# Value products of two heads in 128x64 tiles, projections in 128x64 halves, softmax sums from sums of two steps

## The edit

A value product of one head becomes a 128x64 tile, without the column of ones, and the two heads of a pair take the left and the right half of the array. The softmax sums come from products of a tile of ones, 128x64, again one half for each head. On the diagonal that product reads the exponentials of its own step. In the full steps VectorE first adds the exponentials of two neighbouring steps, and one pair of products reads their sum. Each projection product of windows 0 to 7 is made as two products of 64 columns of weights, in the two halves of the array. The result now lies on 128 partitions, so GpSimd multiplies it in one instruction, and it moves the sums and the reciprocals with two transfers each where there was one. The estimates behind the fill table change too. In the diff, `sum(...)` and `[...]` stand for text that is the same on both sides. Not shown are the renaming of some semaphores, the `memset` of the ones, which moves from GpSimd to VectorE, and the counts that follow from the two transfers.

```diff
 def pe_us(w, s):
-    cols = {2: 0, 3: 512 + 384}.get(i, 512 - step_of(w, (s - 2) % steps_of(w))[3])
-    return 0.12 + (512 - step_of(w, (s + 1) % steps_of(w))[3]) / 2400 + 2 * cols / 2400
+    _, j, _, u0 = step_of(w, (s - 2) % steps_of(w))
+    cols = {2: 0, 3: 2 * (512 + 384)}.get(i, 2 * (512 - u0) if j < 4 else 512 * (1 + j % 2))
+    return 0.21 + (512 - step_of(w, (s + 1) % steps_of(w))[3]) / 2400 + cols / 2400
...
+def pairs_of():
+    n, out = 0, []
+    for w in range(NT):
+        for s in range(steps_of(w)):
+            i = step_of(w, s)[1]
+            n += i >= 4 and i % 2
+            out.append(n)
+    return out
+PAIRS = pairs_of()
...
-        left -= 0.4 * (i < 4) + 1.25 * (i == 1) + 0.75 * sum(...)
+        left -= 0.4 * (i < 4) + 1.25 * (i == 1) + 0.72 * (i >= 4 and i % 2) + 0.75 * sum(...)
...
-        arb = [sb(ph, f"arb{i}", [64, 1024], F32) for i in range(2)]
+        arb = [sb(ph, f"arb{i}", [128, 512], F32) for i in range(2)]
+        aes = [sb(ph, f"aes{i}", [128, 1024], BF16) for i in range(2)]
...
+    def ones():
+        return av[0][:, 4096:4160]
...
 def fill_pe(pe, w):
+        def product(ps, left, right, first, last):
+            if not 0 <= w < NT:
+                return pe.matmul(ps, left, right, start=first, stop=last)
+            for c in (0, 64):
+                x = pe.matmul(ps[c:c + 64, :], left[:, c:c + 64], right, start=first, stop=last, tile_position=(0, c))
+            return x
...
-                    x = pe.matmul(ps, awqk[...], alnt[...], start=dk == 0, stop=dk == 7)
+                    x = product(ps, awqk[...], alnt[...], dk == 0, dk == 7)
...
 def attend(w, s):
             for hh in range(2):
-                x = pe.matmul(PB[4 + hh][0:65, u0:512],
-                              vt[:, (sc % 4) * 1040 + (2 * p + hh) * 65:(sc % 4) * 1040 + (2 * p + hh + 1) * 65],
-                              ae[n % 4][:, hh * 512 + u0:(hh + 1) * 512], start=i == 0, stop=last)
+                c = (sc % 4) * 1024 + (2 * p + hh) * 64
+                x = pe.matmul(PB[4][64 * hh:64 * hh + 64, u0:512], vt[:, c:c + 64],
+                              ae[n % 4][:, hh * 512 + u0:(hh + 1) * 512], start=i == 0, stop=last,
+                              tile_position=(0, 64 * hh))
+            if i < 4:
+                for hh in range(2):
+                    x = pe.matmul(PB[5][64 * hh:64 * hh + 64, u0:512], ones(),
+                                  ae[n % 4][:, hh * 512 + u0:(hh + 1) * 512], start=i == 0, stop=last,
+                                  tile_position=(0, 64 * hh))
             x.then_inc(AS["av_done"], 1)
+            if i >= 4 and i % 2:
+                k = PAIRS[n] - 1
+                pe.wait_ge(AS["es_made"], k + 1)
+                for hh in range(2):
+                    x = pe.matmul(PB[5][64 * hh:64 * hh + 64, :], ones(), aes[k % 2][:, hh * 512:(hh + 1) * 512],
+                                  start=False, stop=last, tile_position=(0, 64 * hh))
+                x.then_inc(AS["es_used"], 1)
...
 def att_act(a):
                     a.wait_ge(AS["av_done"], n - 3)
+                    if PAIRS[n - 3 - n % 2]:
+                        a.wait_ge(AS["es_made"], PAIRS[n - 3 - n % 2])
...
 def att_dve(v, st):
             elif kind == "v":
-                v.tensor_copy(av[t % 5].ap().rearrange("p (a c) -> p a c", c=65)[:, a * 16 + b * 8:a * 16 + b * 8 + 8, 0:64],
-                              ps.rearrange("p (a c) -> p a c", c=64)).then_inc(AS["f_out"], 1)
+                c = a * 1024 + b * 512
+                v.tensor_copy(av[t % 5][:, c:c + 512], ps).then_inc(AS["f_out"], 1)
...
 def u_copy(n):
-            v.tensor_copy(au[n % 2][0:65, :], PW[2][0:65, :]).then_inc(AS["u_out"], 1)
+            if PAIRS[end - 1]:
+                v.wait_ge(AS["es_used"], PAIRS[end - 1])
...
+            v.tensor_copy(au[n % 2][:], PW[2][:]).then_inc(AS["u_out"], 1)
+        def pair_sum(n):
+            k = PAIRS[n] - 1
+            v.wait_ge(AS["e_done"], n + 1)
+            if k >= 2:
+                v.wait_ge(AS["es_used"], k - 1)
+            v.tensor_tensor(aes[k % 2][:], ae[(n - 1) % 4][:], ae[n % 4][:], OP.add).then_inc(AS["es_made"], 1)
...
+                if i >= 4 and i % 2:
+                    pair_sum(n)
...
 def att_pool(g):
-            for hh in range(2):
-                g.tensor_tensor(att_of(w)[hh * 64:hh * 64 + 64, p * TOK:(p + 1) * TOK],
-                                au[n % 2][0:64, hh * 512:(hh + 1) * 512], arb[n % 2][:, hh * 512:(hh + 1) * 512],
-                                OP.mult).then_inc(AS["att"], 1)
-                g.wait_ge(AS["att"], 2 * n + hh + 1)
+            g.tensor_tensor(att_of(w)[:, p * TOK:(p + 1) * TOK], au[n % 2][:, 0:512], arb[n % 2][:], OP.mult
+                            ).then_inc(AS["att"], 1)
+            g.wait_ge(AS["att"], n + 1)
...
-            g.dma_start(out=a_den[n % 2][:], in_=au[n % 2][64:65, :].rearrange("o (p c) -> o p c", c=8)
-                        ).then_inc(AS["den_in"], 16)
+            for hh in range(2):
+                g.dma_start(out=a_den[n % 2][64 * hh:64 * hh + 64, :],
+                            in_=au[n % 2][64 * hh:64 * hh + 1, 512:1024].rearrange("o (p c) -> o p c", c=8)
+                            ).then_inc(AS["den_in"], 16)
...
-            g.dma_start(out=arb[n % 2][:], in_=d_den[n:n + 1, :].partition_broadcast(64)).then_inc(AS[f"rb_in{n % 2}"], 16)
+            for hh in range(2):
+                g.dma_start(out=arb[n % 2][64 * hh:64 * hh + 64, :],
+                            in_=d_den[n:n + 1, 512 * hh:512 * hh + 512].partition_broadcast(64)
+                            ).then_inc(AS[f"rb_in{n % 2}"], 16)
```

More of the change, by code:

```diff
@@ L169, in plan @@
         left = max(act_us(u0), pe_us(w, n - STEP0[w]) + 0.22 * (UPTO[w][n - STEP0[w]] - (UPTO[w][n - STEP0[w] - 1] if n > STEP0[w] else 0)))
-        left -= 0.4 * (i < 4) + 1.25 * (i == 1) + 0.75 * sum(not BY_ACT[k] for k in (ENDS[n - 1] if n else []))
+        left -= 0.4 * (i < 4) + 1.25 * (i == 1) + 0.72 * (i >= 4 and i % 2) + 0.75 * sum(not BY_ACT[k] for k in (ENDS[n - 1] if n else []))
         first = True
@@ L351, in build_nc @@
     FS = [ffn_sems("f1"), ffn_sems("f3")]
-    LS = [{n: sem(f"ln{k}{n}") for n in ("var", "ln", "rstd", "out")} for k in range(3)]
+    LS = [{n: sem(f"ln{k}{n}") for n in ("var", "rstd", "out")} for k in range(3)]
     identb_in, turn_mm, turn_out = sem("identb_in"), sem("turn_mm"), sem("turn_out")
@@ L361, in build_nc @@
     AS = {n: sem("a_" + n) for n in (
-        "lnt_in0", "lnt_in1", "v_ones", "bo_in", "bvrep", "f_psum", "f_out", "f_act", "sq",
+        "lnt_in0", "lnt_in1", "es_made", "es_used", "bo_in", "set_up", "f_psum", "f_out", "f_act", "sq",
         "prod", "prod_ln", "prod_sqrt", "negc", "s_psum", "e_done", "e_mask", "av_done", "u_out", "den_in", "rcp",
@@ L397, in ln_rstd @@
         a.wait_ge(LS[k]["var"], n + 1)
-        a.activation(r, s_mv[:, 2 * (n % 8) + 1:2 * (n % 8) + 2], AF.Ln, bias=c_eps[:, 0:1]).then_inc(LS[k]["ln"], 1)
-        a.wait_ge(LS[k]["ln"], n + 1)
+        a.activation(r, s_mv[:, 2 * (n % 8) + 1:2 * (n % 8) + 2], AF.Ln, bias=c_eps[:, 0:1]).then_inc(LS[k]["rstd"], 1)
+        a.wait_ge(LS[k]["rstd"], 2 * n + 1)
         a.activation(r, r, AF.Exp, scale=-0.5).then_inc(LS[k]["rstd"], 1)
     def ln_apply(v, k, n, x, xn):
-        v.wait_ge(LS[k]["rstd"], n + 1)
+        v.wait_ge(LS[k]["rstd"], 2 * n + 2)
         v.tensor_scalar(xn[:], x[:], s_mv[:, 2 * (n % 8):2 * (n % 8) + 1], s_rs[:, n % 8:n % 8 + 1],
@@ L803, in apply1 @@
             xn_free(n)
-            v.wait_ge(LS[1]["rstd"], n + 1)
+            v.wait_ge(LS[1]["rstd"], 2 * n + 2)
             for b, x in enumerate(halves(n)):
@@ L1305, in fill_pe @@
                 for dk in range(8):
-                    x = pe.matmul(ps, awqk[s % 3][:, dk * 128:(dk + 1) * 128], alnt[t % 2][:, dk * TOK:(dk + 1) * TOK],
-                                  start=dk == 0, stop=dk == 7)
+                    x = product(ps, awqk[s % 3][:, dk * 128:(dk + 1) * 128], alnt[t % 2][:, dk * TOK:(dk + 1) * TOK],
+                                dk == 0, dk == 7)
                     if dk < 7:
@@ L1314, in fill_pe @@
                 for dk in range(8):
-                    x = pe.matmul(ps, alnt[t % 2][:, dk * TOK + a * 128:dk * TOK + (a + 1) * 128],
-                                  awb[s % 3][:, dk * 512:(dk + 1) * 512], start=dk == 0, stop=dk == 7)
+                    x = product(ps, alnt[t % 2][:, dk * TOK + a * 128:dk * TOK + (a + 1) * 128],
+                                awb[s % 3][:, dk * 512:(dk + 1) * 512], dk == 0, dk == 7)
                     if dk < 7:
@@ L1322, in fill_pe @@
                     pe.wait_ge(wb_in[s % 3], 16 * (s // 3 + 1))
-                    pe.wait_ge(AS["att"], 16 * (a // 4 + 1))
+                    pe.wait_ge(AS["att"], 8 * (a // 4 + 1))
                 for p in range(8):
-                    x = pe.matmul(ps, att_of(a // 4)[:, p * TOK + a % 4 * 128:p * TOK + (a % 4 + 1) * 128],
```

(38 more changed lines are left out.)

## What the kernel has to compute

```python
x = x + 0.5 * ffn(layernorm(x))
x = x + attention(layernorm(x))
x = x + 0.5 * ffn(layernorm(x))
# attention:
scores = einsum('bhse,bhte->bhst', q, k) / sqrt(64)      # masked above the diagonal
wv = einsum('bhst,bhte->bshe', softmax(scores), v)
out = concat_heads(wv) @ W_o.T + b_o
# ffn: y = relu(x @ W_fc.T)**2 @ W_proj.T, then 5 thresholded steps per element
```

## Baseline

| quantity | value |
|---|---|
| time, median of 3 runs | 2802.96 us (2801.29 to 2803.66) |
| the profiled execution, core 0: span | 2784.5 us |
| TensorE busy in the span | 2673.6 us (96%) |
| VectorE, ScalarE, GpSimd busy | 1421.1, 1322.8, 431.5 us |
| first and last value product begin | 955.8 and 1917.3 us |
| granted clock, core 0, mean | 0.989 |

### Its profile

The page is one execution under the profiler, slowest core; times in us unless marked ns, Lnnn a source line. Parts: engine busy times, 40 slices in busy tenths (PEclk is TensorE's granted clock), DMA queues, the critical chain, the costliest instruction groups (busy, mean ns, idle before and its releaser), DMA issues.

```text
span 2784.5 us, 40671 instructions; the slowest of 8 cores (2764.2 to 2784.5 us)
## 1 busy us (share of the span) xinstructions
PE 2673.6 (96%) x12624; PEld 1121.6 (40%) x12624; DVE 1421.1 (51%) x2085; ACT 1322.8 (48%) x1955; POOL 431.5 (15%) x556
## 2 busy tenths in 40 slices
PE   6999999999999889999998999999999999999998
PEld 3444444444444333333333333333444444444443
DVE  2188557566566456463435553343355345346344
ACT  5163352452451345577873567886342442442440
POOL 2020010010110143222223332222000000000000
PEclk9999999999999999999999999999999999999999
DMA  9995674674664544443255452334742543543641
GB/s 175 197 293 139 170 208 119 182 204 124 193 193 121 174 141 143 132 139 102 86 151 153 148 171 58 107 111 144 242 136 85 163 151 84 161 152 91 204 152 38
DMA packets 240958, 413.38 MB, mean 148 GB/s; under 512 B 110896, under 2 KB 115024, under 8 KB 233584
## 3 DMA queue, kind: packets, MB, share of 16 engines
q1 hardware_dynamic: 201200, 276.90, 33.7%
q0 software_dynamic: 39552, 133.88, 18.1%
HBM read 328.39 MB, written 92.54 MB: 151 GB/s over the span
## 4 chain that ended last, share of the span: by engine, by line
PE 83%; DMA 9%; DVE 3%; issue 2%; ACT 1%; POOL 1%; DVEq 0%; SPq 0%; ACTq 0%; POOLq 0%
PE pw L433 22%; PE pw L951 15%; PE pw L674 13%; PE pw L1398 9%; PE pw L1306 6%; PE pw L1374 5%; PE pw L1325 3%; PE pw L1315 3%; DMA f1ring<-wfcb 3%; PE pw L1000 2%; PE pw L972 2%; PE pw L634 2%; DMA den<-arcp 1%; DMA arb<-den 1%; ACT ae L1467 1%
## 5 line engine op out<-in xcount | busy, mean ns | idle before, releaser
L1467 ACT ACTIVATE ae<-pw,anegc 128x1024 bf16<-128x1024 f32 (+3 forms) x640 | 618.0, 987 | 300.7 <-PE pw L1374 195.7
L951 PE MATMUL pw<-f3lnt,f3wfc 128*128 128x512 bf16 x2048 | 444.6, 379 | 0.1
L674 PE MATMUL pw<-f1lnt,f1ring 128*128 128x512 bf16 x1648 | 362.0, 381 | 16.3 <-DMA f1ring<-wfcb 15.3
L1398 PE MATMUL pw<-ae,av 128*65 128x512 bf16 (+3 forms) x1280 | 344.7, 359 | 13.5 <-DVE ae L1607 13.3
L1022 ACT ACTIVATE f3r<-pw 128x512 f32<-128x512 f32 x256 | 152.9, 597 | 352.9 <-PE pw L951 352.5
L951 PEld LDWEIGHTS pw<-f3lnt,f3wfc 128*128 128x128 bf16 x2048 | 200.3, 98 | 242.0 <-issue 0.6
L703 ACT ACTIVATE f1r<-pw 128x512 f32<-128x512 f32 x256 | 152.9, 597 | 295.2 <-PE pw L674 267.3
L1306 PE MATMUL pw<-alnt,awqk 128*128 128x512 bf16 x1024 | 270.5, 384 | 15.1 <-DMA awqk<-wkb 4.5
L674 PEld LDWEIGHTS pw<-f1lnt,f1ring 128*128 128x128 bf16 x1648 | 161.2, 98 | 215.4 <-issue 25.3
L1374 PE MATMUL pw<-aq,ak 64*128 64x512 bf16 (+3 forms) x1280 | 230.1, 356 | 5.3 <-ACT ae L1467 3.5
L705 ACT ACTIVATE f1h<-f1r 128x512 bf16<-128x512 f32 x256 | 161.1, 629 | 23.8 <-ACT f1r L703 0.4
(11 more groups left out here) (154 smaller groups left out, 2989.6 us busy)
## 6 DMA issues: line engine op xcount, KB each, us to landing
f3wfc<-wfcb SPq DMA_DIRECT2D x112, 512.0 KB, 4.2
f1ring<-wfcb SPq DMA_DIRECT2D x192, 256.0 KB, 5.6
x<-f1xr POOLq DMA_DIRECT2D x32, 512.0 KB, 6.8
awqk<-wqb SPq DMA_DIRECT2D x64, 256.0 KB, 2.8
awqk<-wkb SPq DMA_DIRECT2D x64, 256.0 KB, 2.7
awb<-wvb SPq DMA_DIRECT2D x16, 1024.0 KB, 7.1
ax<-x SPq DMA_DIRECT2D x32, 512.0 KB, 4.1
arb<-den POOLq DMA_DIRECT2D x64, 256.0 KB, 3.8
```

The source lines that it names most:

```text
L674: x = pe.matmul(PB[fk % 4], w, lnt1(i)[:, dk * TOK:(dk + 1) * TOK], start=dk == 0, stop=dk == 7)
L951: x = pe.matmul(PB[fk % 4], w, t["lnt"][:, dk * TOK:(dk + 1) * TOK], start=dk == 0, stop=dk == 7)
L1398: x = pe.matmul(PB[4 + hh][0:65, u0:512], vt[:, (sc % 4) * 1040 + (2 * p + hh) * 65:(sc % 4) * 1040 + (2 * p + hh + 1) * 65], ae[n % 4][:, ...
L1467: a.activation(c3(ae[n % 4], 2)[:, :, u0:512], c3(PW[n % 2], 2)[:, :, u0:512], AF.Exp, bias=a_negc[w % 2][:, p:p + 1], scale=0.125).then_i ...
```

## Measured

Faster: a run takes 0.73% less time than it did.

The changed kernel took 2782.23 us (median of 20 runs) where the kernel before took 2801.81 us (median of 20 runs on the same chips). The ratio is 0.9927, with a 95% interval from 0.9912 to 0.9941. The change makes the kernel faster by 0.73%, about 20 us. In some executions the cores of a die show a lower granted clock and take some per cent longer; the medians count them, the ratios and their intervals leave them out.

The account below looks back on a forecast made before the run. The prediction took TensorE to bound the attention: 40 us won on products, 8 us lost to late sums, 9 us to weight loads, a few us won on GpSimd, about -25 us; 2778 us, between 2758 and 2814.

Parts of the forecast that it names:

- Two products of 64 columns run side by side: Full attention steps: two value products taking 0.46 us in sequence will run side by side, as four 128x32 norm tiles do.
- 40 us less for the products: Full steps on TensorE: each saves 0.21 us, every second pays 0.21 us for the sums' product; 40 us won.
- next to nothing won or lost on the diagonal steps: 256 diagonal steps: values and ones together need the same columns as before, so nothing is gained.
- Weight loads of the halves: 1808 fill products become pairs with twice the weight loads; at 5 ns each they give back 9 us.
- The strongest way to the other side: Fill products: halves don't hide their weight loads; 30 ns for each of 1808 pairs, 54 us, about 2817 us; slower overall 0.20.
- Keeping the projections in the shape of the values avoids a third change of shape: Projections in halves keep the value products' shape, so a step has two shape changes, as before; some 0.1 us each.
- Late sums on VectorE: 192 sums, 133 us of work beside TensorE; one late behind an evacuation makes TensorE or the exponential wait: 8 us lost.
- ScalarE caps what a full step can win: Full step: the exponential lasts 1.11 us and waits 0.19 us, so 0.2 us at most can be won before ScalarE takes over.
- A few us from one GpSimd multiplication in place of two: Shortest windows: one GpSimd multiplication instead of two shortens the chain of the sums, by a few us.

## Review

### Why the prediction was right in direction and size, and which terms were off

The forecast was 25 us less, and 20 us less were measured (2801.81 to 2782.23 us, ratio 0.9927); the attention, the stage that was changed, lost 23.0 us. It was added up from 40 us won on products, 8 us lost to late sums on VectorE, 9 us lost to the halves of the projections and a few us won on GpSimd.

**The main cause.** TensorE has fewer products to make one behind the other in the 384 full steps, because the two heads' values share one time slot and VectorE takes over half of the softmax sums. In a step before, the two value products took 0.458 us (0.242 us for the first, behind the scores, and 0.216 us for the second). In the changed one both together take 0.240 us, and every second step holds 0.215 us more for the sums. In all, values and sums take TensorE 218.4 us where they took 259.3 us. When VectorE's sums were taken away and TensorE had to make a product of ones in every full step, they took 258.9 us, and the kernel was no faster than before the change (ratio 1.0019); with a product of ones in every second full step only, which leaves the other half of them out of the sums, and no sums on VectorE, it was as fast as the changed one (ratio 0.9922, attention 940.7 us against 971.4 us). So the gain is the 192 pairs of products that VectorE's additions spare, not the side-by-side placement alone.

**Two products of 64 columns run side by side, read from four 128x32 tiles of the kernel before.** Right. The values of two heads have starts 0.003 us apart, and the next product begins 0.240 us behind the first of them. The projections' halves do the same: a pair of halves costs 0.216 us, as a whole product did.

**40 us less for the products.** Right: 384 times 0.218 us less 192 times 0.215 us is 42 us, and 40.9 us were measured over all steps, with next to nothing won or lost on the diagonal steps, as forecast (their three narrower products took 49.0 us before and 49.4 us after). The pair of value products takes 0.024 us longer than one in a row, but the first of the two products in a row did so too behind the scores, so this cancels.

**Weight loads of the halves, 5 ns for each of 1808 pairs, 9 us: too high, a term without a row behind it.** A load of 64 columns took 110 ns in the records and one of 128 columns had taken 98 ns, yet with two loads for each pair the rhythm of the projections stayed at 0.216 us. All projection and norm products together took 475.7 us in place of 470.1 us. Not more than these 5.6 us can be the halves' price; the cores of one execution differ by as much. The strongest way to the other side, 30 ns a pair or 54 us, is out with it. (Its time was added up wrongly: by the forecast's own terms it would have been 2823 us and not 2817 us. Either lies above the stated range, which left this way out.) The Trainium skill (TensorEngine Tiling (Array Packing), Restrictions) says that column tiling disables Fast Weight Load. This trace can't tell whether the 110 ns come of that: the loads of 65 columns in the kernel before, outside column tiles, took 110 ns as well.

**Keeping the projections in the shape of the values avoids a third change of shape.** Right, and decisive. With the projections whole again, the way from values or sums to projections grew by 0.10 us in every such step, TensorE's time for them by 50.4 us and the attention by 32.6 us, as idle time took in 14.6 us; the kernel became slower than before the change (ratio 1.0039). The Trainium skill (TensorEngine Tiling (Array Packing), Key Properties) states that changing the tiling mode drains TensorE; the 0.312 us in place of 0.212 us before a projection product agrees with it.

**Late sums on VectorE, 8 us: too small, and for the wrong cause.** TensorE's idle time in the attention rose by 13.4 us, from 50.8 to 64.2 us. But in the kernel without VectorE's sums it still was 60.4 us, so the 135 us of additions cost 3 to 4 us. The other 10 us had no term in the forecast. Some of it is ScalarE's pace: the scores waited 9.4 us in place of 3.5 us for exponentials, 7.8 us of them in the last window of 512 queries, where few projections are left and ScalarE was busy 125.8 of 139.2 us. With a product of ones in every full step, which makes the steps longer, this wait was 4.4 us. The forecast had said that ScalarE caps what a full step can win, but gave it no price.

The rest are waits for the masks of the diagonal steps, 21.1 us in place of 13.3 us. VectorE's added work doesn't bring them, as they were 20.9 us without it. The traces say where they are. About half of the growth (14.0 us in place of 10.2 us) lies before the first value product of a pair of heads: VectorE first copies out the result of the pair before, in 1.22 us, and then masks, while TensorE makes projection products. The tables that place them have 457 of them in the two steps between in the changed kernel, 492 in the kernel before and 486 in that with the higher fixed estimate alone, where the waits for the masks were 12.6 us. The other half (4.6 us in place of 1.3 us) lies before the third masked step of a pair: three waits in place of one. Each time a GpSimd multiplication ran beside the mask, which lasted 1.37, 1.38 and 1.60 us in place of 0.28 us. Where these coincidences fall depends on the timing of three engines. No run changed the tables or GpSimd's place alone, so both causes are argued from the traces and not shown.

**A few us from one GpSimd multiplication in place of two.** Not to be seen where it was expected: window 0, the shortest, took 80.0 us before and after, and window 4 lost 1.8 us, within what these windows vary between cores.

In sum, the attention's 22 us between its first and last product are 40.9 us won on products, 13.4 us of added idle time and 5.6 us in projections and norms. The large term and its mechanism were right. That the total came so near is in part luck: the idle time was put 5 us too low, the halves at least 3 us and GpSimd a few us too high, and the two sides nearly cancel.

### What to carry to other kernels

Before a product is split into column tiles, add up the columns that TensorE streams per step including those that the split makes necessary: a column of ones that rode along for nothing becomes a product of its own, and the gain is only what another engine takes off it. Keep all neighbouring products in one tile shape, as each change cost 0.10 us here and one more per step cost more (32.6 us of attention) than the whole change won (23.0 us). An engine at 56% busy can take 135 us of additions for 3 us if nothing needs them at once; look at the waits by name before an added load is blamed for idle time. And before a term is called too large, measure it alike in both kernels: the first product behind a change of shape was longer in both.

### What the runs showed of the hardware

Two 128x64 tiles, each with its own 512 columns of data, run together in the time of one: 0.212 to 0.216 us per pair in a row, with a weight load of 107 to 110 ns for each tile hidden. Directly behind products of 64x128 tiles the first pair takes 0.237 us to the next, and a single 128x65 product took 0.242 us there. A change between 64x128, 128x64 and 128x128 tiles adds 0.10 us each time, whichever two they are: 0.316 us from scores to values, 0.312 us from projections to scores, 0.312 us from sums in 128x64 to whole projections. So a change from one kind of column tile to none costs as much as one from row tiles.

A VectorE mask of 128x256 bf16 took 0.28 us (median), and 1.38 us where a GpSimd multiplication of 1.28 us began 0.06 us before it. The kernel before shows the same: a mask took 1.35 us where a multiplication of 1.26 us began 0.06 us before it.
